# Own-keys attention of the second layer, rebuilt around 32-row head slots with keys on the partitions

**Profile.** One profiled execution on the slowest core, in us unless ns is written; L12 is line 12 of the kernel. 1 busy time (PEld: TensorE's weight loads), 2 busy tenths in 40 slices (PEclk: granted clock), 3 DMA queues, 4 the chain that ended last, 5 costly groups with the idle time before them and its releaser, 6 DMA issues. The chain is left out here.

```text
span 922.2 us, 15503 instructions; the slowest of 8 cores (917.4 to 922.2 us)
## 1 busy us (share of the span) xinstructions
PE 810.0 (88%) x5634; PEld 476.7 (52%) x5634; DVE 500.6 (54%) x989; ACT 442.8 (48%) x951; POOL 197.8 (21%) x392
## 2 busy tenths in 40 slices
PE   4998989999989998998788988989888899679886
PEld 3555643333344444444545466666656666456663
DVE  3667488888443688875777723135344215341621
ACT  0221258888855677662176761206717110580540
POOL 1003266665250010000666510010010001001000
PEclk9999999999985799999899999999999998688997
DMA  9300000000000000000700003020042405000000
GB/s 230 83 1 1 0 2 2 2 1 2 2 0 1 1 1 1 1 1 1 238 14 1 2 1 113 0 91 1 1 143 108 134 18 155 6 1 1 1 1 14
DMA packets 10137, 31.80 MB, mean 34 GB/s; under 512 B 2768, under 2 KB 6384, under 8 KB 9296
## 3 DMA queue, kind: packets, MB, share of 16 engines
q1 hardware_dynamic: 9776, 29.34, 10.4%
q10 hardware_dynamic: 288, 1.48, 0.7%
HBM read 30.48 MB, written 0.33 MB: 33 GB/s over the span
## 5 line engine op out<-in xcount | busy, mean ns | idle before, releaser
L1739 DVE TENSOR_REDUCE max_all<-units 128x4 f32<-128x1024 f32 (+1 forms) x120 | 144.0, 1201 | 26.0 <-PE units L1573 13.9
L1709 ACT ACTIVATE l0s_statistics_E<-units,scalars 128x512 f32<-128x512 f32 x160 | 105.2, 690 | 20.5 <-PE units L1590 19.3
L2049 ACT ACTIVATE l0s_apply_E<-units,scalars 128x1024 f32<-128x1024 f32 x80 | 87.8, 1115 | 31.8 <-PE units L1939 31.4
L2137 DVE TENSOR_SCALAR l0s_apply_E_int<-l0s_apply_E 128x1024 bf16<-128x1024 f32 x80 | 57.3, 716 | 38.6 <-ACT l0s_apply_E L2049 37.4
L1590 PE MATMUL units<-l0s_statistics_shifted,arena 32*128 32x256 bf16 x320 | 59.5, 271 | 9.0 <-ACT l0s_statistics_E L1709 8.9
L1709 ACT ACTIVATE l0c_statistics_E<-units,scalars 120x512 f32<-120x512 f32 x80 | 50.5, 685 | 24.0 <-PE units L1587 23.8
L1192 PE MATMUL units<-l0s_wqkv_sb,project_turned 128*128 128x320 f32 x192 | 58.3, 447 | 1.5 <-DVE project_turned L1032 1.5
L1603 PE MATMUL units<-l0s_statistics_E,l0s_statistics_ones 128*32 128x256 f32 x640 | 50.9, 391 | 0.7 <-ACT l0s_statistics_E L1709 0.4
L169 PE MATMUL units<-ident_sb 128*128 128x128 f32 x228 | 31.4, 291 | 19.3 <-DMA ident_sb<-in_ident 11.4
L1192 PEld LDWEIGHTS units<-l0s_wqkv_sb,project_turned 128*128 128x128 f32 x192 | 35.2, 193 | 20.5 <-issue 9.3
L538 ACT ACTIVATE arena<-units,l_bias 128x104 f32<-128x104 f32 (+2 forms) x112 | 36.6, 379 | 14.5 <-DVE l_bias L595 14.5
(11 more groups left out here) (392 smaller groups left out, 1645.7 us busy)
## 6 DMA issues: line engine op xcount, KB each, us to landing
arena<-in_l0f_w SPq DMA_DIRECT2D x1, 3840.0 KB, 15.6
weights<-in_l1f_w SPq DMA_DIRECT2D x1, 3840.0 KB, 15.8
x_sb<-in_x SPq DMA_DIRECT2D x1, 1920.0 KB, 21.2
arena<-in_l0f_w SPq DMA_DIRECT2D x1, 1600.0 KB, 18.8
weights<-in_l1f_w SPq DMA_DIRECT2D x1, 1600.0 KB, 19.0
arena<-in_l_wo SPq DMA_DIRECT2D x1, 1600.0 KB, 9.4
l0s_wqkv_sb<-in_l0s_wqkv ACTq DMA_DIRECT2D x1, 1440.0 KB, 10.0
weights<-in_l1s_wo SPq DMA_DIRECT2D x1, 800.0 KB, 6.7
```

Of the source, the lines that this page charges most:

```text
L1709: nc.scalar.activation(E[0:key_parts, m % E_UNITS, 0:cols], exp_bank(m)[0:key_parts, 0:cols], ACT.Exp, scale=S[0:key_parts, SCORE:SCORE + ...
L1739: nc.vector.tensor_reduce(G.max_all[:, i * HALVES:(i + 1) * HALVES, AT_ONCE * p:AT_ONCE * (p + 1)] .rearrange("p t h -> p h t"), scores_of ...
L2049: nc.scalar.activation(E[0:kk, n % BUFFERS], unit(n)[0:kk, :, 0:KT * N], ACT.Exp, scale=S[0:kk, SCORE:SCORE + 1]).then_inc(exp_ready.sem, 1)
L2137: nc.vector.tensor_scalar(E_int[0:kk, n % BUFFERS].rearrange("p a n -> p (a n)"), E[0:kk, n % BUFFERS].rearrange("p a n -> p (a n)"), MAGI ...
```

**Starting point.**

| what | value |
|---|---|
| median of the runs | 923.65 us |
| profiled execution, slowest core | span 922.2 us |
| PE / DVE / ACT / POOL busy | 810.0 / 500.6 / 442.8 / 197.8 us |
| phase l1s, 608.40 to 677.80 us: PE / DVE / ACT busy | 63.37 / 29.50 / 32.76 us of 69.40 |
| granted TensorE clock in that phase | 1.00 (the 2.4 GHz level) |

**Computes.**

```python
def _attn(x, ctx, wq, wk, wv, wo, bo, heads):        # ctx is h1 here, 256 rows
    q = (x @ wq).reshape(b, n, heads, dh).transpose(0, 2, 1, 3)
    k = (ctx @ wk).reshape(b, j, heads, dh).transpose(0, 2, 1, 3)
    v = (ctx @ wv).reshape(b, j, heads, dh).transpose(0, 2, 1, 3)
    sim = jnp.einsum('bhid,bhjd->bhij', q, k) * scale
    a = jax.nn.softmax(sim, axis=-1)
    out = jnp.einsum('bhij,bhjd->bhid', a, v)
    out = out.transpose(0, 2, 1, 3).reshape(b, n, heads * dh)
    return out @ wo + bo
...
h1 = _ln(x, n1_g, n1_b)
x = _attn(h1, h1, q1, k1, v1, o1_w, o1_b, heads) + x
```

**Change tried.** The phase gets a program of its own. Each head sits in a slot of 32 rows, four heads to a tile of 128 and five tiles. Scores are computed twice. The first pass has the queries on the partitions and contracts over the head's 16 rows; only its row maxima are taken, negated. They go into channel 16 of each slot, are transposed and added to the transposed queries; the keys have ones in that row. The second pass contracts over 17 rows and writes scores less maxima with the keys on the partitions, 512 columns per head, one exponential each. A column of ones beside the values gives the sums in the same product. Four heads share that product's tile of PSUM. The result is copied, transposed, divided, transposed back and projected, with the output weights in 3 tiles in place of 5. The masked key copies, the transposes of the exponentials and their copies, and the row-sum reads are gone. Projection, the first four score pairs and the value product are interleaved, and the first score pass runs four pairs ahead of the second.

```diff
+
+class SlotHeads:
+
+
+
...
+    def tensor_largest(self, pe, j, place):
+        for t in range(HALVES):
+            last = self.P.nc.tensor.transpose(place[:, t * 128:(t + 1) * 128], self.largest[:, t, j, :],
+                                              self.P.G.ident[:, :])
+        last.then_inc(self.largest_turned, 1)
+
+    def vector_shift(self, v, j, place):
+        v.wait_ge(self.largest_turned, j + 1)
+        self.P.nc.vector.tensor_tensor(self.shiftedT[:, j, :], self.qT[:, j, :], place, ALU.add) \
+            .then_inc(self.shifted, 1)
+
+    def tensor_outs(self, pe, j, places):
+        pe.wait_ge(self.sums_read, j + 1)
+        for s, place in enumerate(places):
+            for t in range(HALVES):
+                last = self.P.nc.tensor.transpose(place[:, t * 128:(t + 1) * 128],
+                                                  self.sums_and_outs[:, j, s, t * 128:(t + 1) * 128],
+                                                  self.P.G.ident[:, :])
+        last.then_inc(self.outs_turned, 1)
+
+    def vector_outs(self, v, j, places):
+        nc, h0, h1 = self.P.nc, j * PER_TILE, (j + 1) * PER_TILE
+        v.wait_ge(self.outs_turned, j + 1)
+        by_slot = [place.rearrange("p (t c s) -> p t c s", t=HALVES, s=SLOT) for place in places]
+        for s, slots in enumerate(by_slot):
+            last = nc.vector.reciprocal(self.inverse[:, s, :, h0:h1], slots[:, :, :, ROW])
+        last.then_inc(self.inverse_ready, 1)
+        v.wait_ge(self.inverse_ready, j + 1)
+        for s, slots in enumerate(by_slot):
+            last = nc.vector.tensor_tensor(
+                self.outs[:, s, :, h0 * DH:h1 * DH].rearrange("p t (c d) -> p t c d", d=DH), slots[:, :, :, 0:DH],
+                self.inverse[:, s, :, h0:h1].rearrange("p t (c o) -> p t c o", o=1)
+                .broadcast_to([128, HALVES, PER_TILE, DH]), ALU.mult)
+        last.then_inc(self.normed, 1)
...
+    def tensor_products(self, pe, wo, ks):
+        for k in ks:
+            pe.wait_ge(self.rows_copied, k + 1)
+            for t in range(HALVES):
+                last = self.P.nc.tensor.matmul(self.bank(PRODUCTS_AT + t, 0, C), self.oT[0:CKS[k], k, t * 128:(t + 1) * 128],
+                                               wo[0:CKS[k], k, :], start=k == 0, stop=k == len(CKS) - 1)
+                if k == len(CKS) - 1:
+                    last.then_inc(self.products_ready, 1)
+
...
+    P = Phase(nc, name, G)
+    with P:
+        gb, wq, wk, wv, wo, bo = (P.weight(name + "_" + n) for n in ("gb", "wq", "wk", "wv", "wo", "bo"))
+        slot_ones = P.weight(name + "_slot_ones")
+        norm = TurnedNorm(P, gb, 1, tail_twice=True)
+        S = SlotHeads(P, N, 2, 1, None)
+        bank = S.bank
+        turned_bank, tail_bank = bank(6), bank(7)
+        scratch = P.sb("scratch", [1, 1])
+        projected = P.event("projected", 1).sem
+        keys_copied, queries_copied, values_copied = (
+            P.event(n, 1).sem for n in ("keys_copied", "queries_copied", "values_copied"))
+
+        place_of = lambda j: (4 + 2 * (j // 2 % 2), j % 2 * N)
+        key_place = lambda j: bank(place_of(j)[0], place_of(j)[1], place_of(j)[1] + N)
+        query_place = lambda j: bank(place_of(j)[0] + 1, place_of(j)[1], place_of(j)[1] + N)
+        largest_place = lambda j: bank(7, 0, N) if j else bank(5, N, 2 * N)
+        sums_place = bank(7, N, 2 * N)
+        outs_place = lambda j: [bank(j % 4, 0, N)]
+        rows_place = lambda k: bank(1 + k, 0, N)
+
+        order = [p + 1 - 2 * (p % 2) for p in range(PAIRS)]
+        exp_number = {2 * p + a: 2 * n + a for n, p in enumerate(order) for a in range(2)}
+        exp_bank = lambda e: 4 + e % 3
+        STEPS = range(SLOT_LAG, PAIRS + SLOT_LAG)
+        pairs_at = lambda s: (s if s < PAIRS else None, order[s - SLOT_LAG])
+        summed_at = {2 * j + 7: j for j in range(QT - 1)}
+        turned_at = {11: 0, 12: 1, 13: 2}
+        largest_at = {4: 1, 6: 2, 8: 3, 10: 4}
+
...
+            @block.gpsimd
+            def _(g):
+                nc.gpsimd.memset(S.largest[:, :, :, :], 0.0).then_inc(S.zeroed, 1)
+                norm.gpsimd(g, 0)
+                nc.gpsimd.memset(S.V[:, :, :, :], 0.0).then_inc(S.values_zeroed, 1)
+                g.wait_ge(S.values_zeroed, 1)
+                nc.gpsimd.memset(S.V[:, :, :, DH:DH + 1], 1.0).then_inc(S.values_zeroed, 1)
+                g.wait_ge(*norm.xn_ready.at(0, HALVES))
+                S.gpsimd_bias(bo)
+
+            @block.tensor
+            def _(pe):
+                def project(w, place, j, first):
+                    for k in range(2):
+                        nc.tensor.matmul(place, w[:, k, j * 128:(j + 1) * 128], norm.turned[:, 0, k, :],
+                                         start=first and k == 0, stop=False, skip_group_check=True)
+
+                def tails(j):
+                    for w, place, r in ((wk, key_place(j), 0), (wq, query_place(j), TAIL)):
+                        last = nc.tensor.matmul(place, w[r:r + TAIL, 2, j * 128:(j + 1) * 128],
+                                                norm.turned[r:r + TAIL, 0, 2, :], start=False, stop=True,
+                                                tile_position=(r, 0), skip_group_check=True)
+                    return last
+
+                def values():
+                    for t in range(HALVES):
+                        for k in range(2):
+                            nc.tensor.matmul(bank(6 + t, 0, C), norm.channels(0, k, t), wv[:, k, :],
+                                             start=k == 0, stop=False)
+                    for t in range(HALVES):
+                        r = t * TAIL
+                        last = nc.tensor.matmul(bank(6 + t, 0, C), norm.channels(0, 2, t, r), wv[r:r + TAIL, 2, :],
+                                                start=False, stop=True, tile_position=(r, 0))
+                    last.then_inc(projected, 1)
+
+                def wait_scores(p):
+                    if p >= 2:
+                        pe.wait_ge(S.max_ready, p - 1)
+
+                def scores(p, t):
+                    for a in range(2):
+                        j, r = slot_rows_of(2 * p + a)
+                        last = nc.tensor.matmul(bank(p % 2 * 2 + a, t * N, (t + 1) * N),
+                                                S.qT[r:r + DH, j, t * 128:(t + 1) * 128], S.kT[r:r + DH, j, :],
+                                                start=True, stop=True, tile_position=(r, 0), skip_group_check=True)
+                    if t == HALVES - 1:
+                        last.then_inc(S.scores_ready, 1)
+
+                def wait_shifted(p):
+                    pe.wait_ge(S.shifted, p // 2 + 1)
+                    e = exp_number[2 * p + 1]
+                    if e >= 3:
+                        pe.wait_ge(S.exp_ready, e - 2)
+
+                def shifted_scores(p, k):
+                    for a in range(2):
+                        h = 2 * p + a
+                        j, r = slot_rows_of(h)
+                        last = nc.tensor.matmul(bank(exp_bank(exp_number[h]), k * N, (k + 1) * N),
+                                                S.kT[r:r + KEYED, j, k * 128:(k + 1) * 128],
+                                                S.shiftedT[r:r + KEYED, j, :], start=True, stop=True,
+                                                tile_position=(r, 0), skip_group_check=True)
+                    if k == 1:
+                        last.then_inc(S.turned_scores, 1)
+
+                def sums_and_outs(j):
+                    pe.wait_ge(S.exp_ready, PER_TILE * (j + 1))
+                    pe.wait_ge(S.shifted, min(j + 3, QT))
+                    if j >= 1:
+                        pe.wait_ge(S.sums_read, j)
+                    else:
+                        pe.wait_ge(S.values_zeroed, 2)
+                    for k in range(2):
+                        for c in range(PER_TILE):
+                            r = c * SLOT
+                            last = nc.tensor.matmul(sums_place[r:r + SLOT, :], S.V[:, k, j * PER_TILE + c, :],
+                                                    S.E[:, j % 2, c, k * N:(k + 1) * N], start=k == 0, stop=k == 1,
+                                                    skip_group_check=True)
+                    last.then_inc(S.summed, 1)
+
+                P.warm_bank(pe, 0, WARM_NORM)
+                P.wait_loads(pe)
+                norm.transpose(pe, 0, (0, 1), turned_bank).then_inc(norm.turned_in_psum.sem, 1)
+                norm.transpose(pe, 0, (2,), tail_bank).then_inc(norm.turned_in_psum.sem, 1)
+                P.warm_bank(pe, 0, WARM_TURNED)
+                pe.wait_ge(*norm.turned_ready.at(0, 2))
+                for w, place in ((wk, key_place), (wq, query_place)):
+                    for j in range(2):
+                        project(w, place(j), j, j == 0)
+                tails(0)
+                tails(1).then_inc(projected, 1)
+                for w, place in ((wk, key_place), (wq, query_place)):
```

(226 more changed lines are left out.)

**Forecast.** TensorE paced the old phase; new steps were bound by TensorE or VectorE, then exponentials. Norm 5.5, TensorE stretch 19, steps 19 and closing chain 8 sum to 51.5 against 69 us: gain about 17, kernel 906.5 us, range 900.5 to 913.

**Effect.** Change in run time: -0.21%.

The changed kernel took 920.69 us (median), the kernel before 923.29 us in the same comparison: ratio 0.9979, 95% interval 0.9971 to 0.9986. That is 2.6 us where 17 were forecast. Some executions of this program lose clock on some cores outside the phase, as all executions of the variants small2, second32 and first32 did, so the experiments are read from the phase itself, core by core, and whole-kernel times from undisturbed executions alone.

What follows compares the result with a forecast made beforehand.

Steps and rivals of the forecast that it cites:

- Six and four steps make 19 us: Score steps: six with both passes at about 2.1 us, TensorE or VectorE bound; last four at 1.6, exponential bound.
- The norm: Start of the changed phase, ahead of the projections and the steps: 5.5 us.
- The stretch of projections, values and early scores: TensorE work ahead of the steps: projections, values and first four score pairs, about 19 us.
- The closing chain: Behind the steps: copy, transpose, division, transpose and projection, some 8 us.
- The rival way to a loss: Score steps: without float32 slot overlap, sixteen records cost 4 us; phase 72, kernel 926 us; no chance of its own.

Runs made afterwards that it cites:

- small2: Two extra products of 16 rows and 128 columns in each of the ten steps, against the changed kernel: phase 71.2 to 74.2 us, executions 941.27 to 942.33 us.
- second32: Only the second score pass contracts over 32 rows, the first keeps 16, against the changed kernel: phase 53.6 to 59.3 us, executions 920.24 to 933.35 us.
- first32: Only the first score pass contracts over 32 rows, the second keeps 17, against the changed kernel: phase 53.6 to 63.6 us, executions 929.64 to 944.79 us.

**Why the prediction was wrong.**

**The clock was taken as given, and it fell.** The forecast of a gain of 17 us (906.5 us in all, range 900.5 to 913) was added up from durations at the full clock and had no term for the clock; before the change the whole phase ran at a granted clock of 1.00. The kernel came to 920.69 us, a gain of 2.6. The main cause: the new score products contract over 16 and 17 rows of the array, and soon after these become the bulk of TensorE's work (on the slowest core in the second of the ten steps) its clock falls from 1.00 to 0.50 (1.2 GHz) on every core, until the steps are over some 30 us later. A step scores one pair of heads in the second pass and, in the first six, one in the first pass. With the same instructions over all 32 rows of each slot the clock stayed at 1.00 in the steps, and the phase took 53.6 to 55.0 us in place of 66.0 to 68.3, with 909.34 us for the kernel.

**The step that failed.** "Six and four steps make 19 us", at 2.1 and 1.6 us each, bound by TensorE or VectorE in the first six and by the exponentials in the last four, with the loss of clock put at nothing. On the slowest core the ten steps ran from 632.1 to 665.5 us: 33.4 us. TensorE set the pace: ScalarE waited 17.2 us for it ahead of the exponentials. At the full clock (32-row products, core 0) the steps ran from 629.1 to 650.4 us: 21.3 us. So of the miss of 14 us in this term 12 are the clock and 2 are the estimate. The 2 lie in the last four steps: the first six took 12.5 us there, 2.1 each as forecast, and the last four 8.8 us, 2.2 each. They were not bound by the exponentials: TensorE was busy for 7.9 of the 8.8 us and waited 0.8 for ScalarE, which waited 3.3 for TensorE.

**The other terms missed by less.** The norm was put at 5.5 us and took 7.75 (614.59 less 606.84), 6.35 on a core without the early dip of the clock told of below. The stretch of projections, values and early scores was put at 19 and took 17.5. The closing chain was put at 8 and took 9.7 (8.3 with the clock at 1.00). The sum 7.75 + 17.5 + 33.4 + 9.7 = 68.4 is the phase as measured (68.3). At the full clock it is 53.6, near the 51.5 of the forecast, and the 909.34 us measured there lie inside its range; so most of the 14.4 us missing from the gain (17 forecast, 2.6 measured) is the clock.

**The packing does pay.** The rival way to a loss was that float32 slots do not overlap. They do: sixteen records in four slots took 1.16 us at the full clock, where eight full-height records had taken 1.99. The Trainium skill, "TensorE: Matmul & The Clock Gate", section "Part 3: Packing small matmuls — row/col tiling", says that tiles of differing row groups run at the same time. The traces agree.

**Busy is not enough.** TensorE was busy for 15.00 of 15.00 us at a clock of 0.50. Two extra products of 128 rows a step brought the clock to 1.00 and the phase to 55.2 to 56.6 us; the same two with 16 rows left the clock at 0.50 and made the phase 71 to 74 us. The same page of the Trainium skill, in "Part 1: The HAM clock gate (the "warmup" mystery)", puts the clock down to how busy TensorE has been; in the time a profile calls busy, this case does not agree, and the measurement decides. A hint, no more, was in the trace before: the first layer's statistics phase, which is built on the same slots in bfloat16 and ran at 1.00, contracts over all 32 rows of each (32*128 in its rows); the new phase did not.

**A smaller loss, seen in the trace and not isolated.** Ahead of the projections the first normalised rows took 1.25 us on VectorE where they had taken about 0.44, just while GpSimd cleared the value tile:

```profile
609.02 1.16 POOL L2328 MEMSET l1s_V<- 128x1280 f32 x1
```

```profile
609.11 1.25 DVE L283 TENSOR_SCALAR l1s_xn<-x_sb,l1s_mv,l1s_rstd 128x320 f32<-128x320 f32 x1 [0.83 <-POOL l1s_rstd L295]
```

Before, that clearing came ahead of the statistics' inverse, and TensorE idled 0.83 us here. Now it idles 1.86 us: 0.8 of the 1.03 us more are that row, and the rest is a row of 64 columns that now stands ahead of the transposes. On six of eight cores a dip of the clock follows (0.79 to 0.81 over the first 8 us), where no core had one before. With all products at 32 rows the cores with this dip took 55.0 us and those without it 53.6, so it costs 1.4 us. That the clearing stretched the row, and that the longer gap brings the dip, was not tried.

**What to carry to other kernels.**

Before counting on durations of a stage, ask what the change does to TensorE's clock in it: products cut to 16 and 17 rows halved the clock of all TensorE work around them here, with TensorE busy without a pause. If a slot is 32 rows high and padded with zeros, contract over all 32; it costs no column and here was worth 12 us in the steps. If padding isn't there, a few full-height products in between can pay too: two in each of the ten steps made the phase 55.2 us, against 53.6 with 32 rows, so the twenty cost 1.6 us more than the padding did.

**What was not expected of the hardware.**

- The granted clock depended on the height of the products (the rows they contract over), at equal counts and columns and with TensorE busy nearly all the time: 0.50 with 16 and 17 rows, 1.00 with 32 in both passes, and in between it differed from core to core of one run (53.6 to 63.6 us for the phase).
- Rows of zeros count: the added rows were zero in the queries' operand and still kept the clock up.
- What the clock goes by in full stays open. The product with the values contracts over all 128 rows onto 32 columns of the array (128*32, 1.94 us for sixteen records) and stood in every second step from the fourth on, and the clock was 0.50 all the same.
- At 0.50 the slot products took nearly twice as long (2.08 us for eight records against 1.13), while VectorE's maxima took 1226 ns each at either clock.
